# Graph network kernel: first layer's gathers issued in the plan, edge shares turned there, and the second layer's coefficients picked by GpSimd during the first layer

**Trace summary.** How to read it: one execution, slowest core, us unless ns; L and a number is a source line. 1 busy time by engine, 2 the same in 40 slices (tenths; PEclk the granted TensorE clock), 3 DMA queues, 4 the chain that set the end, 5 groups by cost and what they waited for, 6 DMA issues and landing times. The chain is left out here.

```text
span 2666.1 us, 57889 instructions
## 1 busy us (share of the span) xinstructions
PE 2122.4 (80%) x13342; PEld 1707.6 (64%) x13342; DVE 2051.0 (77%) x5000; ACT 1734.3 (65%) x4659; POOL 1458.1 (55%) x1927
## 2 busy tenths in 40 slices
PE   1689999999949999836766663799999999997554
PEld 0579999999849899835666663455555555554443
DVE  6569999999937788748999994588888788886332
ACT  0256665666639999836666661688888888885332
POOL 0567666666466666237777755765555555510221
PEclk9989999999979999969888886799999999998555
DMA  0456666666649999836887875455445544542998
GB/s 15 112 136 189 189 183 183 189 188 184 180 122 280 286 294 290 278 111 195 245 246 240 243 235 165 128 165 157 149 144 161 155 147 145 159 134 73 408 409 333
DMA packets 495817, 522.88 MB, mean 196 GB/s; under 512 B 56056, under 2 KB 410880, under 8 KB 495680
## 3 DMA queue, kind: packets, MB, share of 16 engines
q1 hardware_dynamic: 450208, 404.48, 48.4%
q0 software_dynamic: 45472, 116.88, 14.9%
HBM read 339.91 MB, written 181.24 MB: 195 GB/s over the span
## 5 line engine op out<-in xcount | busy, mean ns | idle before, releaser
L864 POOL DMA_INDIRECT wide<-x_w,src_at x392 | 378.8, 966 | 171.5 <-issue 81.5
L796 PE MATMUL psum<-wide,sel 128*128 128x128 f32 x2352 | 430.3, 293 | 25.5 <-POOL sel L766 11.6
L796 PEld LDWEIGHTS psum<-wide,sel 128*128 128x128 f32 x2352 | 359.1, 209 | 32.0 <-issue 21.8
L795 PE MATMUL psum<-w_all,nhT 128*128 128x128 f32 x1568 | 310.5, 280 | 34.1 <-DMA wide<-rows_later 16.9
L795 PEld LDWEIGHTS psum<-w_all,nhT 128*128 128x128 f32 x1568 | 240.1, 193 | 44.6 <-issue 19.3
L1415 POOL DMA_INDIRECT wide<-x_w,src_at x196 | 204.4, 1043 | 84.8 <-issue 44.8
L766 POOL TENSOR_SCALAR sel<-ids,rel_now 128x128 f32<-128x128 f32 x392 | 232.2, 605 | 20.1 <-POOL rel_now L760 10.1
L864 POOL DMA_INDIRECT wide<-in_x,src_at x196 | 189.6, 968 | 86.9 <-issue 45.8
L1415 POOL DMA_INDIRECT wide<-x_w,dst_at x196 | 199.3, 1017 | 64.5 <-issue 63.6
L1181 DVE TENSOR_TENSOR wide<-psum,wide 128x512 f32<-128x512 f32 x294 | 200.7, 683 | 42.5 <-PE psum L796 42.2
L834 DVE BATCH_NORM_STATS2 o_st<-wide 128x6 f32<-128x256 f32 x588 | 205.4, 411 | 0.4
(11 more groups left out here) (181 smaller groups left out, 5599.9 us busy)
## 6 DMA issues: line engine op xcount, KB each, us to landing
wide<-x_w SPq DMA_DIRECT2D x196, 520.0 KB
wide<-rows_later SPq DMA_DIRECT2D x1176, 64.0 KB
x_w<-wide SPq DMA_DIRECT2D x98, 520.0 KB
rows_later<-wide SPq DMA_DIRECT2D x147, 256.0 KB, 2.9
x_w<-wide POOLq DMA_DIRECT2D x49, 520.0 KB
wide<-rows_first SPq DMA_DIRECT2D x392, 64.5 KB
wide<-in_x SPq DMA_DIRECT2D x49, 512.0 KB
newT<-wide SPq DMA_DIRECT2D x49, 512.0 KB, 3.5
```

The costliest lines, as they stand in the source:

```text
L795: pe.matmul(o, nhT[:, c, j * P:(j + 1) * P], node_w, start=True, stop=False)
L796: mm = pe.matmul(o, sel[:, c, j, :], win[:, i.phase, c * J + j, 0:D], start=node_w is None, stop=True)
L864: pool.indirect_dma_start(gx_[:, e.phase, k, :], None, x_in, bass.IndirectOffsetOnAxis(src_at[:, a, k:k + 1], 0)).then_inc(ga[a], 16)
```

**Old kernel.**

| | us |
|---|---|
| time, median of 3 runs (lowest, highest) | 2670.16 (2667.82, 2672.49) |
| the profiled execution's own time | 2667.67 |
| its span | 2666.1 |
| PE busy in the span | 2122.4 (80%) |
| DVE busy | 2051.0 (77%) |
| ACT busy | 1734.3 (65%) |
| POOL busy | 1458.1 (55%) |

**Computes.**

```python
h = jnp.maximum(_layernorm(x, axis=-1), 0.0)
x = x + _L0_gnn_ref(h, edge_index, edge_type_8, weight, root, bias)
h = jnp.maximum(_layernorm(x, axis=-1), 0.0)
x = x + _L1_gnn_ref(h, edge_index, edge_type_16, self_weight, bases, base_weights)
...   # two more layers
def _L0_gnn_ref(x, edge_index, edge_type, weight, root, bias):
    src, dst = (edge_index[0], edge_index[1])
    h_src = x[src]
    out = x @ root + bias
    for r in range(N_REL):                       # 8
        mask = (edge_type == r).astype(x.dtype)
        msg = h_src * mask[:, None] @ weight[r]
        agg = jax.ops.segment_sum(msg, dst, num_segments=N_NODES)
        cnt = jax.ops.segment_sum(mask, dst, num_segments=N_NODES)
        out = out + agg / jnp.maximum(cnt, 1.0)[:, None]
    return out
def _L1_gnn_ref(...):                            # for each of 16 types:
        rel_mask = (edge_type == rel)[:, None]
        msgs = jnp.where(rel_mask, gathered, 0.0)
        scattered = jnp.zeros_like(x).at[tails].add(msgs)
        w_rel = jnp.einsum('b,bio->io', coef, bases)
        acc + scattered @ w_rel
```

**Patch.** The four first groups' gathers are issued by GpSimd in the plan block, on semaphores of their own, into a place of `wide` that the plan does not use; the first layer issues from the fifth group on. The load and turning of the shares move to the plan block, and the third block is gone. The second layer's coefficients are picked by GpSimd inside the first layer: type r in step r for the first eight steps (two scalings, two additions each), the other eight in steps 40 to 47, in which no gather is issued any more. Their two inputs are loaded by SyncE after the first node rows. Cut to its core, without hunks that only move tiles:

```diff
@@ -449,6 +452,10 @@
 
         share_dram = nc.dram_tensor("share", [1, EDGES], F32, kind="Internal").ap()
 
+        src_at = sb("src_at", P, BUFS, J, dt=I32)
+        invcnt, eps = sb("invcnt", P, TILES), sb("eps", P, 1)
+        early = [ctx.enter_context(nc.semaphore(f"early{a}")) for a in range(BUFS)]
+        index_0, shared, turned = sems("plan_index", "plan_shared", "plan_turned")
         ld, const, step, picked, pe_done = sems("plan_ld", "plan_const", "plan_step", "plan_pick", "plan_pe")
         blank, run_ld, run_edge, run_f, run_eq, kept = sems("plan_blank", "plan_run_ld", "plan_run_edge", "plan_run_f",
                                                             "plan_run_eq", "plan_kept")
@@ -486,6 +493,9 @@
             later_f = wide[:, at_run + 4608:at_run + 4608 + SPAN]
             before_f = wide[:, at_run + 4864:at_run + 4864 + SPAN]
             share = wide[:, at_run + 5120:at_run + 5120 + SPAN]
+            by_run = wide[0:HALF, 10240:10240 + 2 * P]
+            assert at_run + 5120 + SPAN <= GX_AT
+            first_rows = wide[:, GX_AT:GX_AT + BUFS * J * W].rearrange("p (a j d) -> p a j d", a=BUFS, j=J)
 
             @block.sync
             def _(sp):
@@ -511,6 +521,9 @@
                 sp.wait_ge(run_eq, RUN + 6)
                 sp.dma_start(share_dram.rearrange("a (p q) -> p (a q)", p=P), share).then_inc(kept, 16)
                 sp.wait_ge(kept, 17)
+                sp.dma_start(by_run.rearrange("p (c q) -> p c q", c=2),
+                             share_dram.rearrange("a (c p q) -> p c (a q)", c=2, p=HALF)).then_inc(shared, 16)
+                sp.wait_ge(shared, 16)
 
             @block.gpsimd
             def _(pool):
@@ -530,6 +543,15 @@
                 pool.memset(flags, 0.0).then_inc(const, 1)
                 pool.iota(tile_no, [[HALF, 2]], base=0, channel_multiplier=1,
                           **imprecise).then_inc(const, 1)
+
+                for e in range(BUFS):
+                    pool.tensor_copy(src_at[:, e, :], src_i[:, e * J:(e + 1) * J]).then_inc(index_0, 1)
+                for e in range(BUFS):
+                    pool.wait_ge(index_0, e + 1)
+                    for k in range(J):
+                        pool.indirect_dma_start(first_rows[:, e, k, 0:D], None, x,
+                                                bass.IndirectOffsetOnAxis(src_at[:, e, k:k + 1], 0)
+                                                ).then_inc(early[e], 16)
 
             @block.vector
             def _(dve):
@@ -598,7 +620,10 @@
                                          op1=ALU.add).then_inc(step, 1)
                 dve.wait_ge(step, 16)
                 dve.tensor_copy(window_i[:], start_f).then_inc(step, 1)
-                dve.wait_ge(step, 17)
+                dve.memset(eps[:], EPS).then_inc(step, 1)
+                dve.wait_ge(turned, 1)
+                dve.tensor_copy(invcnt[:], psum[:, 5, 0:TILES]).then_inc(step, 1)
+                dve.wait_ge(step, 19)
 
             @block.tensor
             def _(pe):
@@ -617,6 +642,12 @@
                 pe.matmul(psum[:, 2, 0:1], ones[:], viol, start=True, stop=True).then_inc(pe_done, 1)
                 pe.wait_ge(step, 15)
                 pe.matmul(psum[:, 4, 0:NODE_TILES], ones[:], before_it, start=True, stop=True).then_inc(pe_done, 1)
+
+                pe.wait_ge(shared, 16)
+                for c in range(2):
+                    mm = pe.transpose(psum[:, 5, c * HALF:(c + 1) * HALF], by_run[:, c * P:(c + 1) * P],
+                                      ident[0:HALF, 0:HALF])
+                mm.then_inc(turned, 1)
         end_phase()
 
 
@@ -669,39 +702,6 @@
             mix = masked[:].rearrange("p r q -> p (r q)")[:, 0:TILES * 9]
             att_s = own_sb("att_s", P, 2, 3, J)
 
-
-            ld, ld16, coef_s, tr_s, inv_s = sems("key_ld", "key_ld16", "key_coef", "key_tr", "key_inv")
-            with nc.Block() as block:
-                by_run = wide[0:HALF, 1024:1024 + 2 * P]
-                kind16, types, picked = (wide[:, 8704:8704 + TILES].bitcast(I32), wide[:, 9216:9216 + N_TYPE16 * R1],
-                                         wide[:, 9728:9728 + TILES * R1].rearrange("p (t b) -> p t b", b=R1))
-
-                @block.sync
-                def _(sp):
-                    sp.dma_start(by_run.rearrange("p (c q) -> p c q", c=2),
-                                 share_dram.rearrange("a (c p q) -> p c (a q)", c=2, p=HALF)).then_inc(ld, 16)
-                    sp.dma_start(kind16, type16).then_inc(ld16, 16)
-                    sp.dma_start(types, base_w.broadcast_to([P, N_TYPE16 * R1])).then_inc(ld16, 16)
-                    sp.wait_ge(ld, 16)
-                    sp.wait_ge(ld16, 32)
-
-                @block.tensor
-                def _(pe):
-                    pe.wait_ge(ld, 16)
-                    for c in range(2):
-                        mm = pe.transpose(psum[:, 0, c * HALF:(c + 1) * HALF], by_run[:, c * P:(c + 1) * P],
-                                          ident[0:HALF, 0:HALF])
-                    mm.then_inc(tr_s, 1)
-
-                @block.vector
-                def _(dve):
-                    dve.wait_ge(tr_s, 1)
-                    dve.tensor_copy(invcnt[:], psum[:, 0, 0:TILES]).then_inc(inv_s, 1)
-                    dve.memset(eps[:], EPS)
-                    dve.wait_ge(ld16, 32)
-                    pick_coefficients(dve, coef_s, kind16, types, picked)
-                    dve.wait_ge(inv_s, 1)
-            end_phase()
 
             def steps(body):
 
@@ -807,12 +807,15 @@
                          "o_stat", "o_std", "o_rs", "o_sh",
                          "eh", "etr", "eev", "emask", "emm", "part", "msg", "nh", "ntr", "nev", "sel0", "sel1",
                          "rel0", "rel1",
-                         "ndone", "res", "xb", "mul", "zero"]
+                         "ndone", "res", "xb", "mul", "zero", "types", "pick"]
                 s = dict(zip(names, sems(*[f"{name}_{n}" for n in names])))
 
                 sel_on_dve = ((1,), (0, 1), (1,))[kind]
                 kl, sel_made = ([s[f"{q}{a}"] for a in range(2)] for q in ("kl", "sel"))
                 ga, nl, st, ms, wl = ([s[f"{q}{a}"] for a in range(BUFS)] for q in ("ga", "nl", "st", "ms", "wl"))
+                gathered = 0
+                if kind == 0:
+                    ga, gathered = early, BUFS
                 row_w = MW if kind == 0 else D
 
 
@@ -859,12 +862,26 @@
 
                             wait_apart(pool, s["eh"], e.value * J - (BUFS - 1) * J)
                         pool.tensor_copy(src_at[:, a, :], src_of[:, bass.ds(e.value * J, J)]).then_inc(s["index"], 1)
-                        wait_apart(pool, s["index"], e.value + 1)
+                        wait_apart(pool, s["index"], e.value - gathered + 1)
                         for k in range(J):
                             pool.indirect_dma_start(gx_[:, e.phase, k, :], None, x_in,
                                                     bass.IndirectOffsetOnAxis(src_at[:, a, k:k + 1], 0)
                                                     ).then_inc(ga[a], 16)
 
+                    def pick_type(r):
+                        acc = coef[:, 0:TILES * R1].rearrange("p (t b) -> p t b", b=R1)
+                        if r == 0:
+                            pool.wait_ge(s["types"], 32)
+                        pool.wait_ge(s["pick"], 4 * r + 1)
+                        for b in range(R1):
+                            pool.tensor_scalar(picked[:, :, b], kind16, float(r),
+                                               types[:, r * R1 + b:r * R1 + b + 1], ALU.is_equal,
+                                               ALU.mult).then_inc(s["pick"], 1)
+                        pool.wait_ge(s["pick"], 4 * r + 3)
+                        for b in range(R1):
+                            pool.tensor_tensor(acc[:, :, b], acc[:, :, b], picked[:, :, b],
+                                               ALU.add).then_inc(s["pick"], 1)
+
                     copied = (s["rel0"], s["rel1"])
 
                     def keep_rows(i):
@@ -879,7 +896,9 @@
                         wait_apart(pool, s["o_sh"], i.value + 1)
                         pool.dma_start(row_tile(x_out, i), res[:, i.phase]).then_inc(st[i.phase], 16)
 
-                    for e in range(GATHERED):
+                    if kind == 0:
+                        pool.memset(coef[:, 0:TILES * R1], 0.0).then_inc(s["pick"], 1)
+                    for e in range(gathered, GATHERED):
                         gather(number(e))
                     keep_rows(number(0))
                     sel_on_pool = [c for c in range(2) if c not in sel_on_dve]
@@ -895,6 +914,10 @@
                             keep_rows(i.plus(1))
                         if 1 in sel_on_pool and has(i, 1):
                             selections(pool, sel_made, s["ndone"], i.plus(1), 1, copied, fresh)
+                        if kind == 0 and isinstance(i.value, int) and i.value < FIRST_STEPS:
+                            pick_type(i.value)
```

(25 more changed lines are left out.)

**Effect.** Run time went down by 0.59%.

The changed kernel takes 2655.34 us (median of 5 runs, 2648.16 to 2657.68) against 2670.16 us (2667.82 to 2674.28): a ratio of 0.9941, 95% interval 0.9929 to 0.9952. It is faster by 14.8 us, where 26.7 us were forecast, and lies 2.3 us above the forecast range of 2632 to 2653 us.

What follows compares the result with a forecast made beforehand. The change was taken to act before the first layer, where almost nothing overlaps; from the first product on, PE bounds the prologue. 2670 - 23.5 (start) - 8 (first product) + 5 (early picks) = 2643.5 us, range 2632 to 2653.

Steps and rivals of the forecast that it cites:

- The start of the layer: Between plan and first layer: shares loaded during the plan's last steps, layer starts near 46.8 instead of 70.1, 23.5 us less.
- The first product: First layer's prologue: four groups of rows already there, DVE waits for weights instead, later gather waits go; 8 us more gained.
- The early steps: First eight steps: a 3.2 us pick puts GpSimd about 2 us behind in each; slack takes part, 5 us charged.
- The mechanism: First eight steps: GpSimd falls about 2 us behind in each, and slack before its output is wanted takes part.
- 6 us of slack: First eight steps: some 6 us before GpSimd's output is wanted, taking part of its delay; 5 us charged.
- The last steps: Last steps of the first layer: no gathers there, so the picks are free.
- The rest of the kernel: Behind the first layer: the forecast sum has no term for it.

**Why the prediction was right in direction and wrong in size.**

**The main cause.** The gain at the front of the kernel was 34 us, more than was forecast, and the GpSimd picks gave 13.9 us of it back: with the picks left out the changed kernel took 2641.43 us, with them 2655.34 us (15.5 us apart when each is held against the kernel before of its own set of runs). The front's 34 us are 23.8 us by which the layer starts earlier, mostly the coefficient rounds on VectorE (with them alone left out of the kernel before, the layer started 19.8 us earlier and the time fell by 18.2 us), and 10.2 us for node rows that are gathered in advance. The change took the picks from an engine that did nothing else meanwhile and gave them to one that has next to no time left in a step of the first layer.

**The start of the layer, forecast 23.5 us earlier: right.** It came at 46.3 instead of 70.1 us, 23.8 us earlier. (The forecast start of 46.8 us gives 23.3 us, not 23.5.) The gathers in the plan did not lengthen it; its last DVE instruction of the old path, the window cast, starts at 42.01 us in both.

**The first product, forecast 8 us more: 10.2 us.** This is PE's first product, counted from the layer's start. The wait for gathered rows (DVE until 82.5 us, 12 us after the start) became one for the weights, 4.4 us after the start. With the picks put back on VectorE the first product still came 11.1 us after the layer's start instead of 21.3, and the kernel was 6.2 us faster than before, although that layer started 2.1 us later.

**The early steps, forecast a price of 5 us: 6.9 us.** A step of GpSimd was reckoned at 10.9 us, a pick at 3.2 us, together 14.1 us against a next step of 12.0 us. It measured 14.7 us, against 12.3 us on average over the same eight steps before. The two scalings of a pick take 2.1 us together and the two additions 1.45 us. Their means in the changed kernel (the groups of 127 to 243 us, then the same two operations on VectorE in the kernel before):

```profile
L877 POOL TENSOR_SCALAR wide<-wide 128x196 f32<-128x196 int32 x16 | 16.6, 1043 | 0.9
...
L882 POOL TENSOR_TENSOR coef<-coef,wide 128x196 f32<-128x196 f32 x16 | 11.3, 725 | 0.7
```

```profile
L268 DVE TENSOR_TENSOR coef<-coef,wide 128x196 f32<-128x196 f32 x32 | 10.2, 359 | 0.5
L264 DVE TENSOR_SCALAR wide<-wide 128x196 f32<-128x196 int32 x32 | 8.9, 320 | 0.6
```

The additions ran 2.0 times and the scalings 3.3 times as long on GpSimd. The Trainium skill, "GPSIMD Engine Reference", section "4.1 Engine selection", calls two-input elementwise work about 2x slower on GpSimd and one-input work roughly line-rate. The additions agree with it (725 ns against 359), the scalings do not: 1043 ns against 320, and the measurement decides. The mechanism was as forecast: GpSimd fell about 2 us behind in each step (18.7 us in eight), slack took the first steps, and PE then waited for the one-hot matrices, 2.5 to 2.7 us before its node products at 182.5, 212.3 and 227.1 us, each begun within 0.3 us of the end of the copy with which GpSimd reports the matrices ready. That the charge of 5 us came so near is partly luck: eight times 2 us less the 6 us of slack that the forecast named is 10, not 5, and the slack in the steps before was 4 to 5 us (from GpSimd's copy at 157.89 us to PE's node products at 162.31, for one). PE's groups did lose 11.3 us from the eighth to the fifteenth; 2.7 us came back by the twentieth, which no run isolates. Moved into the 25.7 us in which GpSimd waited for the first node rows, the same eight picks cost 1.4 us, and the kernel took 2649.67 us.

**The last steps, forecast free: 5.9 us. This step of the reasoning failed.** It said that in the last steps GpSimd issues no gathers and so has room. It has room in those that still make edge products, 11.6 us and longer, where it waits 3 us even with a pick. But in the last five of the 49 steps PE, DVE and ACT have no edge group either, and GpSimd's last three steps shrink to 7.9, 7.9 and 5.8 us. Its one-hot matrices, bias and pick fill 8.9 us. The load of one engine was taken off, but the step's length was taken as unchanged. Without picks the time from the 41st to the 49th bias addition was 81.6 us, in the kernel before 81.7, in the changed kernel 87.2.

**The rest of the kernel, put at nothing without a reason: some 6 us. This failed too.** The second layer started 20.8 us earlier, and the median gain is 14.8 us, so some 6 us are lost behind the first layer; 4.6 to 6.7 us of it are in the second layer, which lasted 420.2 and 420.7 us in two profiles before and 425.3 and 426.9 us after. The picks are not it, since without them it lasted 429.2 us. An earlier start alone is not enough either: with only the DVE rounds left out of the kernel before, the second layer started 18.5 us early and lasted 421.5 us, and the time fell by 18.2 us. Nor is it a fixed price: with the first eight picks moved into GpSimd's wait it lasted 420.3 us, though it started 25.6 us early. In the middle of that layer the DMA engines are busy 94 to 95% of the time at full granted clock, in the three profiles read for it (before, changed, without picks), so its length may follow how the transfers fall together. That was not tested, and the cause stays open. Scatter from one execution to the next is not excluded either: the five runs of the changed kernel spread over 9.5 us.

Of the 11.8 us that the forecast missed, 5.9 are the last steps, 1.9 the early steps and about 6 the layers behind; the front gave 2.5 us more than forecast. That leaves half a microsecond unassigned.

**What to carry to other kernels.**

Before work goes to an engine that is "55% busy", read its timeline for one step of the stretch where the work will run, in each of the loop's regimes: steady, start and tail. In the tail here GpSimd had no gathers, but the other engines had no edge groups either, and the shorter step decided that there was no room. Where an engine has one long wait, such as GpSimd's 25.7 us before the first node rows, work put into that wait is nearly free: eight picks cost 1.4 us there and 6.9 us spread over steps.

**What was not expected of the hardware.**

A VectorE addition of 128x4 numbers is held up by a GpSimd addition. The kernel before, timeline, 182 to 185 us:

```profile
182.42 2.18 POOL L875 TENSOR_TENSOR wide<-wide,b_row 128x1024 f32<-128x1024 f32 x1 [0.73 <-ACT nh L1017]
...
183.12 1.50 DVE L775 TENSOR_TENSOR rel_now<-wide,rel 128x4 f32<-128x4 f32 x1
```

The DVE instruction begins at 183.12 and ends at 184.62, GpSimd's ends at 184.60. The group of that line before (161 to 277 us) and after (116 to 233 us):

```profile
L775 DVE TENSOR_TENSOR rel_now<-wide,rel 128x4 f32<-128x4 f32 x9 | 12.3, 1368 | 0.0
```

```profile
L775 DVE TENSOR_TENSOR rel_now<-wide,rel 128x4 f32<-128x4 f32 x8 | 1.2, 152 | 0.0
```

Of the nine before, eight fall beside GpSimd's bias addition, take 1.32 to 1.87 us and end with it; the ninth, at 169.79 us, does not and takes 0.15 us. In the changed kernel's stretched steps none falls beside the bias addition, and the mean is 152 ns. The Trainium skill, "SBUF — State Buffer", section "Terms", says that GpSimd and VectorE share a port pair, held for the whole instruction, while the other blocks. The trace agrees for the bias addition, but not beside the picks: three of the eight start 0.4 to 0.7 us into a pair of GpSimd's scalings and still take 0.15 us, as here in the changed kernel, and the measurement decides.

```profile
184.62 2.52 POOL L877 TENSOR_SCALAR wide<-wide 128x196 f32<-128x196 int32 x2
...
185.25 0.15 DVE L775 TENSOR_TENSOR rel_now<-wide,rel 128x4 f32<-128x4 f32 x1
```

VectorE's longer masking of 128x512 numbers by edge type did not grow beside the picks either: it took 680 ns on average before and 679 to 681 after.
